# 26 spare products on TensorE between the last groups of the first normalisation of a convolution-attention-STU kernel

## The chip, the cores and the metric

The kernel runs on all 8 cores of one Trainium2 chip, cores 0 to 3 on one die and 4 to 7 on the other. The metric is the device time in microseconds (us) of the slowest core. The cores work on independent data: each image of the batch of four goes to two cores, which both compute the first layer and the attention for the whole image and then each the even or the odd tokens of the last part. No core waits for another.

## The reference

```python
x = x + _L0_conv_ref(_gn(x), ...)          # involution: a 7x7 kernel per pixel and group, dilation 2
t = _to_tokens(x)                          # (4, 4096 tokens, 128 channels)
t = t + _L1_attn_ref(_ln_t(t), ...)        # 4 heads, causal attention in windows of 64 tokens
t = t + _L1_ffn_ref(_ln_t(t), ...)         # spectral filters (STU): long convolutions by 16 filters
x = _from_tokens(t, x)
```

`_ln_t` is a layer norm over the 128 channels of every token:

```python
def _ln_t(v, eps=1e-5):
    m = jnp.mean(v, axis=-1, keepdims=True)
    s = jnp.var(v, axis=-1, keepdims=True)
    return (v - m) / jnp.sqrt(s + eps)
```

The change concerns the first of the two `_ln_t`, the one ahead of the attention.

## The kernel before

Everything is written out by hand: each engine (TensorE is `pe`, ScalarE `act`, VectorE `dve`, GpSimd `pool`, SyncE `sp`) has its own list of instructions, and semaphores with counted waits tie the lists together. A block of the program ends when all engines have come to its end. An engine works strictly through its list.

**The block in question** holds the involution of the first layer and the first normalisation. `X` holds the image as 128 channels (partitions) by 4096 tokens. The involution goes in four units of eight rounds (`unit`, `r` from 0 to 7). In the last unit the normalisation runs along with it, and five further rounds (`NORM_ROWS` is 13, so `r` = 8 to 12) finish it alone. The normalisation goes by 8 groups `c` of 512 tokens, and each group goes through these steps, one or two rounds apart:

- `to_rows(c)` on TensorE (line 673): four transposes of `X` into PSUM (`psR`), so that a token lies on a partition; in round `c + 2`.
- `count(c)`, `find(c)` on VectorE (lines 943 and 951): statistics of the four tiles.
- `take_root(c)` on ScalarE (line 765), in round `c + 3`.
- `normalise(c)` on VectorE (lines 956 and 961): reciprocal, and four operations from PSUM into `rows`; in round `c + 3`.
- `to_columns(c)` on TensorE (line 682): four transposes back into the PSUM bank `psB`; in round `c + 4`. It waits for `normalise(c)` and for `columns_out(c - 1)`, since there is one bank.
- `columns_out(c)` on ScalarE (line 769): from PSUM into `XN`; in round `c + 5`.

The order inside a round matters: ScalarE does `take_root(r - 3)` ahead of `columns_out(r - 5)`; VectorE does `count(r - 2)`, `normalise(r - 3)`, `find(r - 2)`; TensorE does `to_rows(r - 2)` ahead of `to_columns(r - 4)`. From round 8 on there is nothing but transposes left for TensorE: groups 6 and 7 to rows, groups 4, 5, 6 and 7 back to columns.

**The next block** begins with the attention on the first 512 tokens: TensorE makes the queries (`queries`, line 1356, 128 x 512 in f32), ScalarE moves them out (line 1701, ahead of which its table is loaded), then TensorE makes the keys (line 1362, same shape), the values (line 1373), a transpose for the largest filter (line 1486), a quarter of the scores (line 1391), the queries of the next 512 tokens, and the rest of the scores. The scores then go through ScalarE (line 1693), GpSimd (the mask, line 1322) and VectorE (row maxima, line 1873, and the subtraction, line 1875). VectorE meanwhile has a long reduction over the matrices (line 1910).

A product of two f32 operands stands in the trace as two records of MATMUL with the same shape, a transpose as one.

The psX bank used by the change, `psX[:, CH:CH + P]`, belongs to the windows of the involution; they are all read out of it (`t_out`, 16 for each of the four units) before round 8.

Of the kernel before, what the change touches and what calls it, by code (L numbers as in the profile page):

```python
# [32 lines left out]
P = 128  # L33
# [7 lines left out]
CH = 512  # L41
# [94 lines left out]
def program(nc, x, w_reduce, b_reduce, w_span, b_span, w_qkv, w_proj, b_proj,  # L136
# [6 lines left out]
    with top:  # L143
# [3 lines left out]
        def ps(name, shape, on):  # L147
            return on.enter_context(nc.psum_tensor(name, shape, F32))

        def sem(name):  # L150
            return top.enter_context(nc.semaphore(name))
# [3 lines left out]
        ident = weights[:, 0]  # L155
        averager = weights[:, 1]
# [272 lines left out]
        with st1:  # L429
# [18 lines left out]
            psX = ps("psX1", [P, 2 * CH], st1)  # L448
# [3 lines left out]
            LAST_UNIT = 3  # L452


            NORM_ROWS = NCH + 5

            raw_in = [sem(f"raw_in{n}") for n in range(RAW)]
# [20 lines left out]
            t_out = sem("t_out1")  # L478
# [5 lines left out]
            UNITS = 4 * B  # L484
# [28 lines left out]
            with nc.Block() as block:  # L513
# [73 lines left out]
                def _(pe):  # L587
# [79 lines left out]
                    def to_rows(c):  # L667
                        pe.wait_ge(o_out, 2 + 4 * LAST_UNIT + c // 2 + 1)
                        if c >= 3:
                            pe.wait_ge(normed, c - 2)  # L670
                        for i in range(TILES):
                            lo = c * CH + i * P
                            last = nc.tensor.transpose(psR[:, c % 3, i], X[:, 0, lo:lo + P], ident[:])
                        last.then_inc(rows_mm, 1)


                    def to_columns(c):
                        pe.wait_ge(normed, c + 1)
                        if c:
                            pe.wait_ge(back, c)  # L680
                        for i in range(TILES):
                            last = nc.tensor.transpose(psB[:, i * P:(i + 1) * P], rows[:, c % 2, i], ident[:])
                        last.then_inc(back_mm, 1)

                    def norm(r):
                        if 0 <= r - 2 < NCH:
                            to_rows(r - 2)
                        if 0 <= r - 4 < NCH:
                            to_columns(r - 4)


                    def unit(b, cl, another):
                        for r in range(8):
                            if r < 7:
                                windows(b, cl, r + 1)
                            elif another:
                                windows(b, cl + 1, 0)
                            involve(b, cl, r)
                            if cl == LAST_UNIT:
                                norm(r)  # L700
                            if another:
                                if r == 1:
                                    reduce(b, cl + 1)
                                for g in MADE[r]:
                                    kernels(b, cl + 1, g)
# [5 lines left out]
                    for cl in range(4):  # L711
                        unit(B - 1, cl, cl < LAST_UNIT)
                    for r in range(8, NORM_ROWS):
                        norm(r)

                @block.scalar
                def _(act):
# [16 lines left out]
                    def reduced(b, d):  # L734
                        u, _, cl = shifted(b, d)
                        act.wait_ge(w_mm, WS * u + 1)
                        nc.scalar.activation(red[0:3 * CR, cl % 2], psW[0:3 * CR, cl % 2], ACT.Identity,
                                             bias=bred_n[:]).then_inc(r_hi, 1)
# [32 lines left out]
                    def norm(r):  # L771
                        if 0 <= r - 3 < NCH:
                            take_root(r - 3)
                        if 0 <= r - 5 < NCH:
                            columns_out(r - 5)

                    def unit(b, cl, another):
                        for r in range(8):
                            if r < 7:
                                windows_out(b, cl, r + 1)  # L780
                            elif another:
                                windows_out(b, cl + 1, 0)
                            if cl == LAST_UNIT:
                                norm(r)
                            if another and r == 1:
                                reduced(b, cl + 1)
                            row = 8 * cl + r
                            for k in range(min(WEIGHS, WEIGHS * row // WEIGH_ROWS), min(WEIGHS, WEIGHS * (row + 1) // WEIGH_ROWS)):
                                weigh(k // 2, k % 2)
# [5 lines left out]
                    for cl in range(4):  # L795
                        unit(B - 1, cl, cl < LAST_UNIT)
                    for r in range(8, NORM_ROWS):
                        norm(r)

                @block.vector  # L800
                def _(dve):
# [163 lines left out]
                    def norm(r):  # L965
                        if 0 <= r - 2 < NCH:
                            count(r - 2)
                        if 0 <= r - 3 < NCH:
                            normalise(r - 3)
                        if 0 <= r - 2 < NCH:  # L970
                            find(r - 2)

                    def unit(b, cl, another):
                        for r in range(8):
                            if cl < LAST_UNIT and r in COSINES[cl]:
                                cosines(sum(map(len, COSINES[:cl])) + COSINES[cl].index(r))
                            if another:
                                if r == 1:
                                    reduced_low(b, cl + 1)
                                for g in MADE[r]:  # L980
                                    kernels_out(b, cl + 1, g)
                            if r % 2:
                                add(b, cl, r // 2)
                            if cl == LAST_UNIT:
                                norm(r)
# [13 lines left out]
                    for cl in range(4):  # L999
                        unit(B - 1, cl, cl < LAST_UNIT)  # L1000
                    for r in range(8, NORM_ROWS):
                        norm(r)
# [19 lines left out]
        with st2:  # L1022
# [218 lines left out]
            UNITS = 8  # L1241
# [10 lines left out]
            t_out = sem("t_out")  # L1252
# [865 lines left out]
def build_program():  # L2118
    nc = bass.Bass("TRN2", target_bir_lowering=False)
    shapes = {"x": [P, T], "w_reduce": [CR, P], "b_reduce": [CR], "w_span": [GC * TAPS, CR], "b_span": [GC * TAPS],  # L2120
              "w_qkv": [3 * P, P], "w_proj": [P, P], "b_proj": [P], "sigma": [NK], "filters": [P, PIECES, VK],
              "m_u": [P, NE, AR * P], "m_raw": [P, M_CHUNKS, 2, NE, M_COLS], "log_weights": [NE], "gumbel": [NE],
              "flags": [FLAGS]}
    ins = {n: nc.dram_tensor(n, shape, F32, kind="ExternalInput").ap() for n, shape in shapes.items()}
    out = nc.dram_tensor("out", [P, HALF], F32, kind="ExternalOutput").ap()
    program(nc, **ins, out=out)
    return nc
# [38 lines left out]
```

## Time and profile before

| | us |
|---|---|
| median of 3 runs | 518.15 (516.83 to 518.55) |
| the profiled execution, its time | 523.29 |
| its span, slowest core (core 1) | 521.7 |
| spans of its other cores | 506.7 to 514.4 |

The span is the time from the first to the last instruction of a core. The rows shown below are of this one profiled execution, of its slowest core unless another is named. "PEclk" is the mean TensorE clock that was granted in a stretch: 1.00 is 2.4 GHz, 0.50 is 1.2 GHz. In a timeline a row is a run of like instructions of one line: start, time from the first start to the last end, engine, line and operation, output and inputs, shapes, number of instructions, and in brackets how long the engine was idle ahead of it and which instruction's end it then waited for. TensorE's rows overlap by the time that its pipeline takes to drain, so "busy" on TensorE is not its share of peak.

### The profile page before, as it was taken

How to read it: one execution, taken by the hardware profiler on the slowest of the kernel's cores; microseconds unless marked ns; L12 is line 12 of the kernel's file. 1: busy time of each engine (PE TensorE's matmuls, PEld its weight loads, DVE VectorE, ACT ScalarE, POOL GpSimd, SP SyncE). 2: the span in 40 equal slices, each digit the busy share in tenths (PEclk: the TensorE clock that was granted, in tenths of full speed). 3: DMA queues.
4: the chain of work that ended last, by engine and by line, in shares of the span. 5: the costliest groups of instructions: out<-in, count | busy, mean ns of one | idle time of the engine just before them, and what ended most of it. 6: DMA issues, size and time to landing. Idle time of an engine off the chain costs nothing.

```text
span 521.7 us, 15556 instructions; the slowest of 8 cores (506.7 to 521.7 us)
## 1 busy us (share of the span) xinstructions
PE 422.4 (81%) x6127; PEld 323.6 (62%) x6127; DVE 345.6 (66%) x577; ACT 280.6 (54%) x438; POOL 147.0 (28%) x151
## 2 busy tenths in 40 slices
PE   0235886978785598898748998799999999999997
PEld 0124674757574255455535433388888888888876
DVE  4688384867578378748784884867777777777602
ACT  0343572848643356556445982656666666666512
POOL 7389058685420055111200794000000000000000
PEclk9995798999888599989987999689999999999999
DMA  5400042333200001959995455989979899980002
GB/s 146 111 22 1 3 131 77 111 98 89 80 3 2 22 1 32 285 175 271 279 168 121 163 198 155 154 160 170 175 167 171 166 165 171 181 178 10 1 0 82
DMA packets 50338, 61.25 MB, mean 117 GB/s; under 512 B 6650, under 2 KB 45148, under 8 KB 47964
## 3 DMA queue, kind: packets, MB, share of 16 engines
q1 hardware_dynamic: 50268, 60.27, 50.6%
q8 instruction: 50, 0.82, 0.7%
q14 instruction: 20, 0.16, 0.1%
HBM read 40.33 MB, written 19.92 MB: 115 GB/s over the span
## 4 chain that ended last, share of the span: by engine, by line
PE 47%; DVE 8%; issue 5%; ACT 4%; DMA 1%; SPq 1%; POOL 0%; DVEq 0%; ACTq 0%; POOLq 0%
PE psZT L1633 24%; PE psS L1615 5%; PE psZT L1615 3%; PE psZT L1654 2%; PE psS L1497 2%; PE psZT L1356 1%; PE psZT L1438 1%; DVE shared L2097 1%; DVE red L1873 1%; PE psS L1391 1%; PE psZT L1407 1%; PE psS L1555 1%; PE psZT L1373 1%; DVE red L1880 1%; DVE f_m L1947 1%
## 5 line engine op out<-in xcount | busy, mean ns | idle before, releaser
L1633 PE MATMUL psZT<-shared,M 128*128 128x256 f16 x1152 | 141.7, 274 | 0.6 <-DVE shared L2097 0.6
L1633 PEld LDWEIGHTS psZT<-shared,M 128*128 128x128 f16 x1152 | 112.8, 98 | 15.7 <-issue 1.3
L2097 DVE SCALAR_TENSOR_TENSOR shared<-psS,scales,shared 128x1024 f16<-128x1024 f32 x64 | 81.3, 1281 | 32.2 <-ACT shared L1837 32.2
L1837 ACT ACTIVATE shared<-psS,scales 128x1024 f16<-128x1024 f32 x64 | 70.8, 1115 | 47.9 <-PE psS L1615 34.4
L2097 DVE SCALAR_TENSOR_TENSOR shared<-psZT,scales,shared 128x1024 f16<-128x1024 f32 x32 | 41.0, 1282 | 15.4 <-ACT shared L1837 15.3
L744 ACT ACTIVATE win<-psX 100x512 f32<-100x512 f32 x64 | 35.0, 593 | 23.5 <-PE psX L641 23.5
L1837 ACT ACTIVATE shared<-psZT,scales 128x1024 f16<-128x1024 f32 x32 | 35.7, 1115 | 22.0 <-PE psZT L1615 16.2
L1322 POOL TENSOR_SCALAR_AFFINE_SELECT shared<-shared 64x1024 f32<-64x1024 f32 x16 | 18.8, 1177 | 86.6 <-ACT shared L1693 85.9
L641 PE MATMUL psX<-weights,strip 128*100 128x128 f32 x256 | 39.2, 300 | 4.8 <-issue 2.5
L1615 PE MATMUL psS<-filt_room,U 96*128 96x256 f16 x256 | 39.9, 280 | 2.7 <-DMA U<-ufreq 2.2
L904 DVE COPY wide<-psW 100x1024 f32<-100x1024 f32 (+1 forms) x32 | 33.9, 1087 | 8.8 <-PE psW L625 7.3
L641 PEld LDWEIGHTS psX<-weights,strip 128*100 128x100 f32 x256 | 30.8, 141 | 7.7 <-issue 6.2
L625 PE MATMUL psW<-red,taps 98*128 98x64 f16 x512 | 22.5, 205 | 13.7 <-DVE wide L904 7.0
L553 POOL TENSOR_TENSOR M<-M 128x512 f32<-128x512 f32 x16 | 23.0, 1437 | 37.9 <-ACT M L756 37.9
L659 PE MATMUL psM<-wide,win 100*32 100x32 f32 x2048 | 26.5, 203 | 7.0 <-issue 4.5
L659 PEld LDWEIGHTS psM<-wide,win 100*32 100x32 f32 x2048 | 22.4, 115 | 14.4 <-issue 14.3
L1615 PEld LDWEIGHTS psS<-filt_room,U 96*128 96x128 f16 x256 | 25.2, 99 | 8.5 <-issue 4.9
L625 PEld LDWEIGHTS psW<-red,taps 98*128 98x128 f16 x512 | 19.5, 105 | 15.7 <-issue 15.0
L1615 PE MATMUL psZT<-filt_room,U 96*128 96x256 f16 x128 | 20.1, 280 | 2.2 <-DVE shared L2097 2.2
L1391 PEld LDWEIGHTS psS<-shared 32*64 32x64 f32 x512 | 8.0, 140 | 19.2 <-issue 19.0
L608 PE MATMUL psW<-strip,wrT 128*96 128x256 f32 x32 | 12.1, 538 | 8.3 <-POOL strip L543 8.3
L915 DVE SCALAR_TENSOR_TENSOR X<-psM,span_m,X 128x256 f32<-128x256 f32 x32 | 15.4, 481 | 5.1 <-PE psM L659 3.3
(242 smaller groups left out, 734.8 us busy)
## 6 DMA issues: line engine op xcount, KB each, us to landing
filt<-filt_room SPq DMA_DIRECT2D x16, 768.0 KB, 8.5
filt_room<-filt SPq DMA_DIRECT2D x48, 256.0 KB, 5.8
raw<-m_raw SPq DMA_DIRECT2D x16, 512.0 KB, 4.2
filt_room<-filt SPq DMA_DIRECT2D x48, 128.0 KB, 5.1
ufreq<-shared SPq DMA_DIRECT2D x48, 128.0 KB, 2.1
U<-ufreq SPq DMA_DIRECT2D x48, 128.0 KB, 3.1
U<-ufreq SPq DMA_DIRECT2D x48, 64.0 KB, 3.5
X<-x SPq DMA_DIRECT2D x4, 512.0 KB, 7.7
```

The costliest lines, as they stand in the source:

```text
L553: nc.gpsimd.tensor_tensor(half_m[:, n % 2], part[:, 0:2], part[:, 2:4], ALU.add).then_inc(paired, 1)
L625: last = nc.tensor.matmul(psW[:, (cl + 1 + g) % 2, at * BLKS:(at + 1) * BLKS], taps_all[:, tap:tap + P], red[:, cl % 2, at * BLKS:(at + 1) ...
L641: last = nc.tensor.transpose(psX[0:WINP, nb * P:(nb + 1) * P], flat[:, nb, 40 * r:40 * r + WINP], ident[:])
L659: last = nc.tensor.matmul(bank[32 * ct:32 * ct + 32, :, r % 2 * 4:r % 2 * 4 + 4, nb * 4:nb * 4 + 4], win[:, r % 2, nb, 32 * ct:32 * ct + 3 ...
L744: nc.scalar.activation(win[:, r % 2, 4 * half:4 * half + 4].rearrange("p n c -> p (n c)"), psX[0:WINP, half * CH:(half + 1) * CH], ACT.Cop ...
L904: nc.vector.tensor_copy(band[:, cl % 2, :, g, 0:mine], src[:, :, 0:mine]).then_inc(w_out, 1)
L915: nc.vector.scalar_tensor_tensor(out=xv, in0=psM[:, q % 2, g * 256:(g + 1) * 256].rearrange("p (m x) -> p m x", m=8), scalar=span_m[:, 4 + ...
L1322: nc.gpsimd.affine_select(out=rows, in_=rows, compare_op=ALU.is_ge, fill=NEG, base=0, pattern=[[0, NPAIR * HEADS], [-1, WIN]], channel_mul ...
L1615: last = nc.tensor.matmul(slots_c[n % SLOTS_C][:, wl * COLS:(wl + 1) * COLS], U[0:ROWS_UF, s, w, q * P:(q + 1) * P], moving, start=True, s ...
L1633: last = nc.tensor.matmul(psZ[:, s, 0:2 * XS], M[:, mh, q, k * P:(k + 1) * P], Y[:, s, yh, q, 2 * k:2 * k + 2].rearrange("p r x -> p (r x) ...
L1837: nc.scalar.activation(dst, src, ACT.Copy, scale=scales[:, 0:1]).then_inc(y_hi, 1)
L2097: nc.vector.scalar_tensor_tensor(out=low, in0=src, scalar=scales[:, 0:1], in1=high, op0=ALU.mult, op1=ALU.subtract).then_inc(y_lo, 1)
```

## The change

In rounds 8, 9, 10 and 11 TensorE makes 5, 5, 8 and 8 extra products, each the f32 identity (128 x 128) by the constant matrix `averager` (128 x 128), into a part of `psX` that nothing reads. They stand between `to_rows` and `to_columns` of the round, and the first of a round waits on `t_out`. Nothing else changes.

```diff
+            RESTS = {8: 5, 9: 5, 10: 8, 11: 8}
...
+                    def keep_busy(n):
+                        if n:
+                            pe.wait_ge(t_out, 16 * UNITS)
+                        for _ in range(n):
+                            nc.tensor.matmul(psX[:, CH:CH + P], ident[:], averager[:], start=True, stop=True, skip_group_check=True)
+
                     def norm(r):
                         if 0 <= r - 2 < NCH:
                             to_rows(r - 2)
+                        keep_busy(RESTS.get(r, 0))
                         if 0 <= r - 4 < NCH:
                             to_columns(r - 4)
```

TensorE's list from `to_rows(6)` in round 8 to the keys of the attention, before (673 is `to_rows`, 682 `to_columns`, 1356 the queries, 1362 the keys; the branches are the end and the start of a block):

```order
L673 MATMUL psW<-weights,X 128x128 x4
L682 MATMUL psW<-weights,wide 128x128 x4
L673 MATMUL psW<-weights,X 128x128 x4
L682 MATMUL psW<-weights,wide 128x128 x12
L513 UNCONDITIONAL_BRANCH
L1350 UNCONDITIONAL_BRANCH
L1356 MATMUL psZT<-XN,weights 128x512
L1362 MATMUL psZT<-XN,weights 128x512
```

The same stretch of the changed kernel, where lines are three or twelve further on (676 is `to_rows`, 685 `to_columns`, 694 the spare product):

```order
L676 MATMUL psW<-weights,X 128x128 x4
L694 MATMUL psX<-weights 128x128 x5
L685 MATMUL psW<-weights,wide 128x128 x4
L676 MATMUL psW<-weights,X 128x128 x4
L694 MATMUL psX<-weights 128x128 x5
L685 MATMUL psW<-weights,wide 128x128 x4
L694 MATMUL psX<-weights 128x128 x8
L685 MATMUL psW<-weights,wide 128x128 x4
L694 MATMUL psX<-weights 128x128 x8
L685 MATMUL psW<-weights,wide 128x128 x4
L516 UNCONDITIONAL_BRANCH
L1362 UNCONDITIONAL_BRANCH
```

The four `to_columns` of rounds 8 to 11 now each have spare products ahead of them; the lists of the other engines are as they were.

## Rows read from the trace of the kernel before

**Rows 1.** The page: its first line, and the chain that ended last, by engine.

```profile
span 521.7 us, 15556 instructions; the slowest of 8 cores (506.7 to 521.7 us)
...
PE 47%; DVE 8%; issue 5%; ACT 4%; DMA 1%; SPq 1%; POOL 0%; DVEq 0%; ACTq 0%; POOLq 0%
```

**Rows 2.** Stretches of core 1: length, PE busy (records), PEclk, DMA share, GB/s.

```profile
156.00:162.00 6.00, 3.95 (x147) 1.00 0.02 4
162.00:166.00 4.00, 1.27 (x9) 0.84 0.00 0
...
180.00:184.00 4.00, 4.00 (x35) 0.50 0.01 4
184.00:188.00 4.00, 3.87 (x73) 0.85 0.00 0
...
216.00:220.00 4.00, 1.66 (x73) 0.92 0.81 239
```

**Rows 3.** Timeline of TensorE, core 1, round 8 to the attention's second 512 tokens.

```profile
162.59 0.60 PE L673 MATMUL psW<-weights,X 128*128 128x128 f32 x4
165.79 1.08 PE L682 MATMUL psW<-weights,wide 128*128 128x128 f32 x4 [2.60 <-ACT XN L769]
166.67 1.06 PE L673 MATMUL psW<-weights,X 128*128 128x128 f32 x4
168.48 1.09 PE L682 MATMUL psW<-weights,wide 128*128 128x128 f32 x4 [0.75 <-ACT XN L769]
171.71 1.09 PE L682 MATMUL psW<-weights,wide 128*128 128x128 f32 x4 [2.15 <-ACT XN L769]
173.64 1.09 PE L682 MATMUL psW<-weights,wide 128*128 128x128 f32 x4 [0.84 <-ACT XN L769]
175.73 2.04 PE L1356 MATMUL psZT<-XN,weights 128*128 128x512 f32 x2 [1.00 <-PEq L513]
179.89 2.04 PE L1362 MATMUL psZT<-XN,weights 128*128 128x512 f32 x2 [2.12 <-ACT shared L1701]
181.86 1.98 PE L1373 MATMUL psZT<-weights,XN 128*64 128x64 f32 x32
...
184.51 1.46 PE L1356 MATMUL psZT<-XN,weights 128*128 128x512 f32 x2
...
186.81 1.10 PE L1362 MATMUL psZT<-XN,weights 128*128 128x512 f32 x2
187.84 1.15 PE L1373 MATMUL psZT<-weights,XN 128*64 128x64 f32 x32
```

**Rows 4.** Timeline of VectorE, core 1, the same stretch.

```profile
167.84 0.89 DVE L943 BATCH_NORM_STATS2 bn_ln<-psW 128x6 f32<-128x128 f32 x4 [0.44 <-PE psW L673]
...
171.89 1.37 DVE L961 TENSOR_SCALAR wide<-psW,mv,rstd 128x128 f32<-128x128 f32 x4 [0.53 <-DVE rstd L956]
...
184.45 4.40 DVE L1910 TENSOR_REDUCE rng<-matrices 128x1 f32<-128x4096 f32 x1
...
190.80 1.20 DVE L1873 TENSOR_REDUCE red<-shared 128x16 f32<-128x1024 f32 x1
```

**Rows 5.** Timeline of ScalarE, core 1, end of the block and start of the next.

```profile
174.82 0.60 ACT L769 ACTIVATE XN<-psW 128x512 f32<-128x512 f32 x1 [1.33 <-PE psW L682]
177.85 1.28 ACT L1701 ACT_TABLE_LOAD   x1 [2.43 <-PE psZT L1356]
```

**Rows 6.** Timeline of TensorE, core 1, at the end of the kernel.

```profile
508.12 1.46 PE L1654 MATMUL psZT<-inv,wave 128*128 128x256 f32 x6
509.41 0.49 PE L1646 MATMUL psZT<-weights,matrices 128*128 128x128 f32 x3
```

**Rows 7.** Timeline of TensorE, core 4, columns of groups 6 and 7.

```profile
167.79 1.09 PE L682 MATMUL psW<-weights,wide 128*128 128x128 f32 x4 [1.59 <-ACT XN L769]
169.71 1.09 PE L682 MATMUL psW<-weights,wide 128*128 128x128 f32 x4 [0.84 <-ACT XN L769]
```

**Rows 8.** A stretch of core 2, all its 15 records transposes; columns as in rows 2.

```profile
255.40:259.40 4.00, 1.84 (x15) 1.00 0.93 264
```

## The prediction

> **What bounds the kernel now.** I read the page first: core 1 is the slowest, and TensorE holds 47% of the chain that ended last [rows 1]. Most of that lies behind 300 us, where the change does nothing. What counts here is the end of the first normalisation and the start of the attention, so I cut TensorE's time there into stretches and looked at its clock. From 156 to 162 us it is granted in full, 3.95 us busy of 6. From 162 to 166 it is busy 1.27 of 4 and the mean clock is 0.84: it has gone from 2.4 to 1.2 GHz inside the stretch. From 180 to 184 it is still 0.50, with TensorE busy throughout; 0.85 from 184 to 188 says that it comes back after 1.2 us of that stretch (0.15 x 4 / 0.5), at 185.2 [rows 2]. So the last rounds of the normalisation and the first products of the attention run at half clock, without a pause of TensorE above 2.60 us ahead of the fall [rows 3].
>
> Next the timeline: who waits for that? In rounds 8 to 11 the columns of groups 4 to 7 start at 165.79, 168.48, 171.71 and 173.64, each released by ScalarE's `columns_out` (line 769) [rows 3]. That chain hangs mainly on VectorE, which works almost without a break and waits once for TensorE: 0.44 us for the rows of group 7, slow at half clock [rows 4]. Behind the last group the queries start at 175.73; ScalarE loads its table for 1.28 us only when they are done [rows 5], and the keys start at 179.89. From the keys on, TensorE has no pause and everyone waits for it [rows 3].
>
> **The change, part by part.** It removes nothing and adds 26 f32 products, 52 records of 128 columns.
>
> *Price of one spare product.* The trace has no f32 product of 128 columns by 128. The nearest: six records of 256 columns start at 508.12 and the next instruction at 509.41, that is 0.215 us a record [rows 6]; a spare product is two records of 128, the same number of columns, 0.215 us. The other end is a quarter of the keys' 512 columns, start to start 187.84 - 186.81 = 1.03 us, so 0.26 us [rows 3]. I take 0.215, since it is a steady stream of back-to-back records as the spare ones are: five are 1.08 us, eight are 1.72. At half clock it is twice that, 0.43 (the keys' quarter there: (181.86 - 179.89) / 4 = 0.49 [rows 3]).
>
> *Where they lie, core 1, at full clock.* Round 8: behind the rows of group 6, which end at 163.19; they are through by 164.3, and the columns of group 4 can't start before 165.79. Cost nothing, cover 1.5 us. Round 9: behind the rows of group 7, which at full clock end near 166.9; through by 168.0, the columns of group 5 come at 168.48: cover 0.5 us. Round 10: the eight start 0.43 us behind the start at 168.48 (four transposes at half a 256-column record each) and are through at 170.63. The columns of group 6 now come at 171.71 - 0.44 = 171.27, since VectorE's wait of 0.44 is gone: cover 0.64. Round 11: the eight start at 171.27 + 0.43 = 171.70 and end at 173.42. Without them the columns of group 7 could start at about 172.8: `normalise(7)` ended at 171.89 + 1.37 = 173.26, now at 172.82 [rows 4], and ScalarE is done with group 6 by about 172.7. So the last eight stand on the path, for 0.6 us. Cover is gone there by the design of the round, whatever the clock does.
>
> *What the held clock gives back.* The columns of group 7 start at 173.42 and take 0.63 instead of 1.09; `columns_out` then ends 0.07 + 0.60 later, at 174.72. Before it ended at 174.82 + 0.60 = 175.42 [rows 5]. First term: -0.70 us on core 1. On core 4 VectorE had no such wait: columns of group 6 at 167.79, the eight until 167.79 + 0.43 + 1.72 = 169.94, against 169.71 [rows 7], +0.23, and -0.46 from the faster transposes: -0.23. Second term: the queries at full clock take 1.10 instead of 2.04 (as the keys do at 186.81 [rows 3]): -0.94. All of it passes on, since ScalarE's table load starts when the queries end.
>
> Third term: keys to scores. Before, from the keys' start to the next queries is 184.51 - 179.89 = 4.62 us, all at half clock; the same list at full clock is 1.03 for the keys, about 1.08 for the values, and half of the rest (a transpose and 16 records of scores, 0.67 before), 2.6 in all. The next queries lose another 0.35. If the clock stayed full this would be -2.35. I don't think that it does. From the end of the group 7 columns (174.05) to the keys (178.25) TensorE is busy for 1.10 us of 4.2, with pauses of 1.0 and 2.1 us. Both like stretches of before ended in a fall: 1.27 busy of 4 (162 to 166) and 1.66 of 4 (216 to 220, mean clock 0.92) [rows 2]. After a fall the clock comes back only under unbroken work: before, 5.3 us after the keys' start. Bounds for the low stretch behind the keys' start: 0 and 5.3 us, worth -2.35 and 0, 0.44 us each. I take 3.5 us, nearer to the upper end, since the fall comes late, at or just ahead of the keys, but it is the same unbroken work that has to bring it back: -0.8.
>
> The sum: -0.70 - 0.94 - 0.80 = -2.4 on core 1, -0.23 - 0.94 - 0.80 = -2.0 on a core like 4; I take -2.2. The profiled execution would go from 523.29 (span 521.7 and 1.6 around it) to 521; it is 5 us above the median, all of it in core 1's span, so I put the difference on the median: 518.15 - 2.2 = 516.0. What arrives at 190.80 as the row maxima of the scores [rows 4] starts a chain in which everything depends on what is ahead; I expect the gain to reach the end whole.
>
> **A rule against the trace.** In the four microseconds from 255.4 on core 2 all 15 records are transposes, TensorE is busy for 1.84 us, and the clock stays at 1.00 [rows 8]. The Trainium skill (TensorE: Matmul & The Clock Gate, Part 4, PE-mode transpose) says that the full clock doesn't engage for transposes, as they don't count as TensorE being busy in the same way. By row 8 the transposes of each round help the spare products to hold the clock, and the sum is the -2.2 above; by the rule the spare products would be alone, which is the first rival below. The trace speaks against the rule here.
>
> **The rivals.** (1) *The fives don't hold the clock*: it falls near 165 as before, and the spare products of rounds 9 and 10 run at 0.43 us. Round 9: 167.73 + 2.16 = 169.9 against 168.48, +1.4. Round 10: 169.9 + 0.85 + 3.44 = 174.2 against 171.71, +2.5 in all. By then TensorE has worked for 8 us nearly unbroken and the clock comes back: 174.2 + 0.43 + 1.72 = 176.3 against 173.64, +2.7. Then -0.46, -0.94 and -0.80 as above: +0.5, 518.7, no measurable change. For it: the rounds offer only 1.9 us of work in 2.7 to 3.2. Against it: rows 8, and 156 to 162 with 3.95 of 6. By the Trainium skill's rule on transposes this would be the case. (2) *The clock stays full through the table load too*: -0.23 to -0.70, -0.94, -2.35, so about -3.8, 514.4. For it: the longest single pause falls from 2.60 to 2.1 us. Against it: the two like stretches above. VectorE's 4.40 us reduction, begun right behind the values [rows 4], would still leave that room, as it moves with them. (3) *Slower*: the clock is low when round 10 begins and stays low through round 11, so that both eights and their transposes are paid at half clock on the path: 174.2 + 0.85 + 3.44 = 178.5 against 173.64, +4.8, less 0.94 and 0.80: +3.1, 521.2. It decides from a fall ahead of 168.5 with no return by 174. Against it: 11 us of nearly unbroken work, where before about 5 brought the clock back. (4) *The gain is had and given back*: further on, falls as that at 219 come or not according to where the pauses lie, worth 1 to 2 us each on a single core, and the slowest core decides. 518.
>
> **How the numbers follow.** Forecast 0.52; rival (2) 0.15; rivals (1) and (4) 0.25; rival (3) 0.08. The forecast's own range, with the third term from 0 to -2.0 and the price of a product up to 0.26 (+0.4 in round 11), is -1.0 to -3.4. No change from a faster one can be told below 0.3%, 1.55 us. Faster: 0.40 of the forecast's 0.52, all of (2), 0.02 of (4): 0.57. Slower: (3) and 0.02 of (1): 0.10. Same: 0.33. The range goes down to just beyond (2), 513.7, and up past (1), 518.8.
>
> **What would show it.** In the new profile: clock 1.00 from 150 us until the last columns on every core; eights of 1.7 us; the second eight ending later than `normalise(7)`; the block's end 0.2 to 0.7 us sooner counted from the columns of group 4; queries of 1.1 us; a fall between the queries and the values, with keys at about 2 us; row maxima 2 to 2.5 us sooner. I am wrong if the clock is at 0.50 ahead of the block's end, if the keys run in 1.1 us on most cores, or if the gain at the row maxima isn't there at the end.

## The result and the profile after

| | before | changed |
|---|---|---|
| median, us | 518.55 | 514.79 (511.22 to 521.66, 7 runs) |
| ratio of the times, 95% interval | | 0.9887 (0.9844 to 0.9930) |
| profiled execution, spans of the cores | 506.7 to 521.7 | 503.2 to 513.3 |

By the ratio the kernel is faster by 1.1%, some 5.9 us (3.6 to 8.1 by the interval); 2.2 were forecast. The two medians of the table lie only 3.8 us apart. The change ran twice more with other kernels, and the ratios repeat: 0.9884 (0.9849 to 0.9919) and 0.9889 (0.9857 to 0.9920), with medians 6.5 and 5.8 us apart; so I go by some 5.9. In some executions of any of these kernels one die runs at a lower granted clock and takes longer, as in the profiled one of the kernel before (core 1: 521.7); the ratios leave such executions out. I read steps as means over the eight cores and add two further profiles of the kernel before.

The changed kernel's page, its first line and its chain by engine; they answer to [rows 1]:

```profile
span 513.3 us, 15664 instructions; the slowest of 8 cores (503.2 to 513.3 us)
...
PE 47%; DVE 8%; issue 4%; ACT 3%; SPq 2%; DMA 1%; POOL 0%; DVEq 0%; ACTq 0%; POOLq 0%
```

Stretches of core 1 of the changed kernel (length, PE busy and its records, PEclk, DMA share, GB/s), to be held against [rows 2]:

```profile
156.00:162.00 6.00, 4.49 (x152) 1.00 0.02 4
162.00:166.00 4.00, 2.18 (x18) 1.00 0.00 0
166.00:174.00 8.00, 7.02 (x60) 1.00 0.01 3
176.00:180.00 4.00, 1.88 (x4) 0.78 0.24 66
180.00:184.00 4.00, 4.00 (x85) 0.80 0.02 4
184.00:188.00 4.00, 3.69 (x97) 1.00 0.00 0
216.00:220.00 4.00, 4.00 (x61) 1.00 0.99 295
```

The clock is full up to 174; it falls once, between 176 and 184. TensorE's timeline on the same core (L694 is the spare product; 1368, 1374, 1385 are the queries, keys and values), which answers to [rows 3]:

```profile
163.46 1.28 PE L694 MATMUL psX<-weights 128*128 128x128 f32 x10
166.22 0.63 PE L685 MATMUL psW<-weights,wide 128*128 128x128 f32 x4 [1.48 <-ACT XN L781]
...
167.13 1.28 PE L694 MATMUL psX<-weights 128*128 128x128 f32 x10
168.90 0.63 PE L685 MATMUL psW<-weights,wide 128*128 128x128 f32 x4 [0.50 <-ACT XN L781]
169.37 1.95 PE L694 MATMUL psX<-weights 128*128 128x128 f32 x16
171.58 0.63 PE L685 MATMUL psW<-weights,wide 128*128 128x128 f32 x4 [0.26 <-ACT XN L781]
172.05 1.95 PE L694 MATMUL psX<-weights 128*128 128x128 f32 x16
173.83 0.60 PE L685 MATMUL psW<-weights,wide 128*128 128x128 f32 x4
175.44 1.10 PE L1368 MATMUL psZT<-XN,weights 128*128 128x512 f32 x2 [1.01 <-PEq L516]
178.66 2.05 PE L1374 MATMUL psZT<-XN,weights 128*128 128x512 f32 x2 [2.12 <-ACT shared L1713]
180.63 1.59 PE L1385 MATMUL psZT<-weights,XN 128*64 128x64 f32 x32
```

Only the last eight are on the path: there TensorE waits for nobody, and the columns of group 7 start 1.78 us behind the products' start. The queries take 1.10 us, but the keys 2.05: half clock again. VectorE's last normalisation and the first row maxima of the scores, core 1, for [rows 4]:

```profile
171.76 1.37 DVE L973 TENSOR_SCALAR wide<-psW,mv,rstd 128x128 f32<-128x128 f32 x4 [0.53 <-DVE rstd L968]
...
188.60 1.20 DVE L1885 TENSOR_REDUCE red<-shared 128x16 f32<-128x1024 f32 x1
```

And ScalarE's last columns and its table load, for [rows 5]:

```profile
174.53 0.60 ACT L781 ACTIVATE XN<-psW 128x512 f32<-128x512 f32 x1 [1.62 <-PE psW L685]
176.62 1.28 ACT L1713 ACT_TABLE_LOAD   x1 [1.49 <-PE psZT L1368]
```

To see where the 5.9 us are I cut the time from the columns of group 4 to the end at marks that both kernels have. The row maxima are the eight starts of VectorE's line 1873 (1885 in the changed kernel), one for each 512 tokens. Each number is a mean over the eight cores, worked out from the starts in the trace; "before" is the mean of three profiles of it (or of it with products at the very end), "changed" of three of the changed kernel.

| step, us | before | changed | difference |
|---|---|---|---|
| columns of group 4 to the queries | 9.62 | 9.23 | -0.4 |
| queries to keys | 4.16 | 3.21 | -0.95 |
| keys to the 1st row maxima | 10.63 | 10.47 | -0.2 |
| 1st to 4th row maxima | 28.70 | 28.40 | -0.3 |
| 4th to 5th row maxima | 15.27 | 13.18 | **-2.1** |
| 5th to 6th row maxima | 10.30 | 11.33 | +1.0 |
| 6th to 8th row maxima | 17.41 | 17.20 | -0.2 |
| 8th row maxima to the end | 252.76 | 251.98 | -0.8 |
| sum | 348.85 | 345.00 | -3.9 |

The first two rows, 1.3 us, are the mechanism forecast. The largest term, 2.1 us, stands 40 us further on, where no line was changed. The profiles' sum is smaller than the measured difference: over all runs that the ratios use, the mean of the eight spans fell by 5.5 and 5.1 us in the two repeats, and the profiles are single samples of that.

Core 1 before, TensorE's timeline (L1391 the scores, L1424 the values weighted by the probabilities):

```profile
217.60 0.33 PE L1391 MATMUL psS<-shared 32*64 32x64 f32 x5 [0.85 <-DVE filt_room L1940]
219.41 0.50 PE L1391 MATMUL psS<-shared 32*64 32x64 f32 x11 [1.49 <-issue]
...
272.73 1.28 PE L1424 MATMUL psZT<-shared 64*32 64x64 f32 x37 [4.55 <-issue]
```

After 5 of 16 equal products TensorE stands still for 1.49 us and waits for nothing that the profile shows; the clock then falls ([rows 2], 216 to 220). In the three profiles of the kernel before, pauses of this kind longer than 0.1 us lie, behind 170 us, at the 3546th, the 4159th and the 4279th record of TensorE's list of products, the first on 23 of 24 cores, and on four and two cores also at the 4400th and the 4514th. The changed kernel has them at numbers of the same series (3546, 3792, 4160, 4399), but its code stands 52 records further back in the list. The 3546th is now among L1436's (L1424 before), as on core 5 of the changed kernel:

```profile
208.86 0.87 PE L1436 MATMUL psZT<-shared 64*32 64x64 f32 x47 [0.88 <-issue]
209.66 0.37 PE L1403 MATMUL psS<-shared 32*64 32x64 f32 x16
...
222.33 0.33 PE L1403 MATMUL psS<-shared 32*64 32x64 f32 x3 [1.17 <-issue]
...
243.26 0.36 PE L1403 MATMUL psS<-shared 32*64 32x64 f32 x11 [0.89 <-issue]
```

There most of it is hidden, as VectorE still has the filters of line 1940 (1952 here) to make before the scores may start. Without a pause the scores wait for them for 0.85 us, as in the first line from core 1 above; behind a pause of 0.88 us they start at once. In the three profiles of the changed kernel 13 of 24 cores have no pause there. Up to 0.88 us (eight cores) it costs at most 0.2: the 4th and 5th row maxima are 12.93 to 13.13 us apart. What exceeds that counts, 13.41 and 13.68 us behind pauses of 1.15 and 1.42, and behind the one of 1.77 the clock fell and it is 16.96. In the scores nothing hides it: the maxima are 13.60 to 17.68 us apart on the 23 cores, and on 15 of 24 the clock fell there, in the changed kernel on one. Core 1 of the changed kernel has 12.93, and before (here) 17.67, its fall included:

```profile
218.67 1.21 DVE L1873 TENSOR_REDUCE red<-shared 128x16 f32<-128x1024 f32 x1
...
236.34 1.22 DVE L1873 TENSOR_REDUCE red<-shared 128x16 f32<-128x1024 f32 x1 [0.17 <-DVE f_m L1947]
```

### The profile page after: what moved, and what is told of

It is laid out like the page before. It is cut to its first block, busy times and chain, and to the rows that moved or that the text cites. A ratio compares the mean times of both kernels' runs of the same rounds, so it can differ in the third digit from the quotient of the medians.

```text
span 513.3 us, 15664 instructions; the slowest of 8 cores (503.2 to 513.3 us)
## 1 busy us (share of the span) xinstructions
PE 422.8 (82%) x6179; PEld 326.5 (64%) x6179; DVE 348.3 (68%) x577; ACT 280.5 (55%) x438; POOL 146.6 (29%) x151
## 4 chain that ended last, share of the span: by engine, by line
PE 47%; DVE 8%; issue 4%; ACT 3%; SPq 2%; DMA 1%; POOL 0%; DVEq 0%; ACTq 0%; POOLq 0%
PE psZT L1645 25%; PE psS L1627 5%; PE psZT L1627 3%; PE psZT L1666 2%; PE psS L1509 2%; PE psZT L1450 2%; PE psZT L1368 2%; PE psS L1403 1%; PE psZT L1419 1%; DVE shared L2109 1%; DVE red L1892 1%; ACT shared L1718 1%; PE psZT L1385 1%; DVE red L1885 1%; PE psZT L1374 1%
## 5 line engine op out<-in xcount | busy, mean ns | idle before, releaser
L644 PE MATMUL psX<-weights,strip 128*100 128x128 f32 x256 | 37.9, 293 | 5.4 <-ACT win L756 3.2
L2123 DVE SCALAR_TENSOR_TENSOR xo<-psZT,alive,xo 128x256 f32<-128x256 f32 x8 | 3.9, 484 | 22.2 <-PE psZT L1666 22.2
```

The lines of the kernel that those rows point to most:

```text
L644: last = nc.tensor.transpose(psX[0:WINP, nb * P:(nb + 1) * P], flat[:, nb, 40 * r:40 * r + WINP], ident[:])
```

## The experiments

"Record" means a record of a product in TensorE's list. Ratios are to the kernel before on the same chip, with their 95% interval.

**The work or the list.** The 26 products at their places, shrunk to 32 by 32 by one column: the list is as long as the changed kernel's, the work is gone.

```diff
-nc.tensor.matmul(psX[:, CH:CH + P], ident[:], averager[:], start=True, stop=True, skip_group_check=True)
+nc.tensor.matmul(psX[0:32, CH:CH + 1], ident[0:32, 0:32], averager[0:32, 0:1], start=True, stop=True, skip_group_check=True)
```

> The 26 spare products stay at their places but shrink to 32x32 by one column: the list of instructions is as long as in the change, the work is gone. This makes no difference to the output. Theory A (the held clock gives all of the gain, directly and by what follows): clock at 0.50 from the last rounds of the normalisation to behind the keys as before, time 518, ratio 1.00. Theory B (about 1.3 us of the gain comes from the clock, the rest from the 104 added instructions, which move the places at which TensorE's list is fetched): the block's end as before, TensorE's pause at its 3546th MATMUL in the transposed products (line 1436 there) and none above 1.5 us near 265 us, time about 515, ratio 0.993.

0.9934 (0.9908 to 0.9961). Nothing holds the clock. Core 3, stretches:

```profile
162.00:166.00 4.00, 3.88 (x34) 0.50 0.00 0
166.00:174.00 8.00, 5.47 (x33) 0.50 0.12 36
```

The queries run in 2.05 us and reach the keys after 4.16 us as before. Yet 0.7% of the change's 1.1% is there: the 4th and 5th row maxima are 13.25 us apart on average, and the pause at the 3546th record, on four of eight cores, again lies in L1436 (core 1 of this kernel):

```profile
216.09 0.87 PE L1436 MATMUL psZT<-shared 64*32 64x64 f32 x47 [1.15 <-issue]
```

So a good part of the gain doesn't need the products' work. By the middle of the intervals it is the greater part; their ends allow from a third to four fifths.

**The same work in fewer records.** The same 3328 columns as eight products of up to 512 columns (16 records).

```diff
-RESTS = {8: 5, 9: 5, 10: 8, 11: 8}
+RESTS = {8: (4, 1), 9: (4, 1), 10: (4, 4), 11: (4, 4)}
...
+for tiles in n:
+    nc.tensor.matmul(psX[:, CH:CH + tiles * P], ident[:], weights[:, 0:tiles], start=True, stop=True, skip_group_check=True)
```

> The same 3328 spare columns in 8 products of up to 512 columns instead of 26 of 128: 16 records of MATMUL added instead of 52. Theory A: the same as the change, ratio 0.989, clock full until the last columns. Theory B: the clock part of 1.3 us is there, the places of the fetches lie 36 records away from those of the change; the 3546th MATMUL is again a transposed product (line 1436), later ones differ, so between 0.990 and 0.997.

0.9917 (0.9889 to 0.9944). The clock is held and the columns of group 4 reach the keys in 12.37 us (changed 12.44, before 13.78). The 4th to 5th maxima stay at 15.05. The pause at the 3546th record lies in L1436 here too, 11 records ahead of the scores, on all eight cores; core 0:

```profile
216.70 0.41 PE L1436 MATMUL psZT<-shared 64*32 64x64 f32 x11 [1.46 <-issue]
217.07 0.38 PE L1403 MATMUL psS<-shared 32*64 32x64 f32 x16
```

Where it takes 0.65 us (two cores) the maxima are 12.98 us apart, where it takes 1.5 to 2.3 (six cores) 14.9 to 16.2. So the place alone isn't enough: the pause must also be shorter than what VectorE's lateness hides, and why it is longer with 16 added records than with 52 is open. This is the held clock without the gain further on; the mean of the eight spans fell by 3.6 us, more than the 1.4 in the block, and I can't place the rest.

**The list longer by one whole spacing.** The pauses are some 124 records apart, so 124 added records should bring them back to the code that they hit before.

```diff
+FILL = {8: 16, 9: 8, 12: 12}
...
+for _ in range(FILL.get(r, 0)):
+    nc.tensor.matmul(psX[0:32, CH:CH + 1], ident[0:32, 0:32], averager[0:32, 0:1], start=True, stop=True, skip_group_check=True)
```

> The change plus 36 products of 32x32 by one column in rounds 8, 9 and 12, so that TensorE's list is longer by 124 records of MATMUL instead of 52: near one whole distance between two of its pauses (124 to 125 records), so that they fall into the same work as before. Theory A: the gain stays, ratio 0.990 (0.5 to 1 us lost to the small products in round 12). Theory B: the clock part alone, less that loss: ratio 0.998, and the pause is back in the scores (line 1391 of before).

0.9980 (0.9947 to 1.0013): the gain is gone, although the block keeps it (12.58 us to the keys). Core 1, the timeline:

```profile
215.02 0.35 PE L1406 MATMUL psS<-shared 32*64 32x64 f32 x9 [1.21 <-issue]
...
257.27 1.11 PE L1495 MATMUL psZT<-weights,wave 128*128 128x128 f32 x4 [4.63 <-issue]
```

The pause is back in the scores (L1406 here), 16.7 us between the 4th and 5th maxima, and a later one takes 3.0 to 4.6 us on every core. 36 tiny products (72 records) undid nearly all that the 26 spare ones had brought; 0.7 us of it are lost ahead of the first row maxima.

**The gap ahead of the keys filled.** Eight more products between the first queries and the keys, where ScalarE loads its table.

```diff
+if st.s == -1:
+    for _ in range(8):
+        nc.tensor.matmul(psS[:, 0, 0:P], ident[:], averager[:], start=True, stop=True, skip_group_check=True)
```

> The change plus 8 spare products of 128 columns in TensorE's 2.1 us pause between the first queries and the first keys. Theory of the third term (the clock falls in that pause and takes back what the keys, values and scores could win): the clock stays full, keys in 1.1 us instead of 2.0, keys to first row maxima 8.9 us instead of 10.8, block to row maxima 2 us less than the change. If the row maxima are bound by VectorE's reduction of 4.40 us, 1 us or less. Time against before 0.985 by the first, 0.988 by the second; the 16 further records move the fetches again, by up to 1 us either way.

0.9840 (0.9803 to 0.9876). Core 1:

```profile
175.26 1.10 PE L1368 MATMUL psZT<-XN,weights 128*128 128x512 f32 x2 [1.00 <-PEq L516]
176.20 1.95 PE L1459 MATMUL psS<-weights 128*128 128x128 f32 x16
178.48 1.10 PE L1374 MATMUL psZT<-XN,weights 128*128 128x512 f32 x2 [0.33 <-ACT shared L1716]
```

No fall at all there on any core, keys in 1.10 us, and from keys to the first maxima 8.56 us in place of 10.47: 1.9 to 2.1 us. But the list is now 68 records longer, and a pause at the 4160th record takes 2.8 to 4.0 us: 6th to 8th maxima 20.8 in place of 17.2. In the profile nothing is left of it at the end (345.0 us from the columns of group 4, as in the change); the ratio is lower than the change's in its three series, within the intervals.

**Controls.** The kernel before, the change, and the kernel before with 26 tiny products at the very end of TensorE's list, which shift nothing ahead of them.

```diff
+for _ in range(26):
+    nc.tensor.matmul(psS[0:32, 0, 0:1], ident[0:32, 0:32], averager[0:32, 0:1], start=True, stop=True, skip_group_check=True)
```

> The kernel before itself once more, for a second profile of it and to see what an unchanged kernel measures: ratio 1.000 within its interval. Both theories: TensorE's pauses at its 3546th, 4159th and 4279th MATMUL, on most cores, clock at 0.50 from the last rounds of the normalisation to behind the first keys on all 8.

> The change itself once more, on the chip of the other runs: ratio near the 0.989 first measured, and a second profile. Both theories: clock full until the last columns, low between the first queries and the scores on all 8 cores; pauses at the 3546th, 3792nd and 4160th MATMUL.

> The kernel before with the 26 small products (32x32 by one column) at the end of TensorE's list, behind the last inverse product, where nothing waits for them: as much added as with the small products in the normalisation, but no instruction of the attention moves. This makes no difference to the output. Theory B (place in the list counts): ratio 1.000, pauses where before has them. If merely the number of instructions or a new build gave the 0.993: 0.993 again.

1.0000 (0.9960 to 1.0041), 0.9884 (0.9849 to 0.9919) and 0.9989 (0.9960 to 1.0019). 52 records behind all work are worth nothing; ahead of it, 0.7%.

**Both gaps filled, at three lengths of the list.** Wide products in the rounds and two in the gap, with tiny products in rounds 8 to 10 to set the length: 16, 8 or 32 of them (the last as 16, 8 and 8 in rounds 8, 9 and 10), 52, 36 or 84 records in all. The diff is against the wide kernel above.

```diff
+for _ in range(16 if r == 8 else 0):
+    nc.tensor.matmul(psX[0:32, CH:CH + 1], ident[0:32, 0:32], averager[0:32, 0:1], start=True, stop=True, skip_group_check=True)
...
+if st.s == -1:
+    for _ in range(2):
+        nc.tensor.matmul(psS[:, 0], ident[:], weights[:, 0:4], start=True, stop=True, skip_group_check=True)
```

> The rounds' spare columns in 8 wide products (16 records), two products of 512 columns in the pause between the first queries and keys (4 records), and 16 small products of 32x32 by one column in round 8 (32 records): TensorE's list is as long as the change's, 52 records more than before. If the pauses hang on the length of the list, they are those of the change (none above 1.5 us, against 3.3 to 4.0 at the 4160th MATMUL with 68 records), and with the clock held through the gap the time is that of the change less 2.2 us: ratio 0.980 or below. If length doesn't matter: the same as with eight spare products in the gap, 0.984.

> As the kernel with 16 small products, wide spare products and the pause behind the first queries filled, but with 8 small products: TensorE's list is 36 records longer than before instead of 52. If the length decides where the pauses fall: keys to first row maxima 8.6 us as in both kernels with that pause filled, and fourth to fifth row maxima between the 15.0 of 16 records and the 13.0 to 13.8 of 52, other steps unlike both. Time 0.980 to 0.992 of before.

> The same with 32 small products in rounds 8, 9 and 10: 84 records more than before. Keys to first row maxima 8.6 us; the pauses behind the 4150th MATMUL fall at other work than with 52 or 68. Time 0.980 to 0.998 of before, the higher the nearer to the 124 records at which most of the gain was lost.

0.9878 (0.9840 to 0.9915), 0.9816 (0.9762 to 0.9869) and 0.9881 (0.9822 to 0.9939). All three take 8.56 us from the keys to the first maxima on every core. With 52 records the pauses are the change's again (3792nd and 4160th record) and the ratio is the change's too (0.9884 in the same series). That missed what was expected, 0.980 or below: the 1.8 us that the profile has gained on the change by the first row maxima are gone at the end (344.8 us for both), and the mean of the eight spans is lower by 0.7 us only. With 36 records the mean pause behind 170 us is the smallest of the three, 1.0 us a core in all against 2.9 with 52, and the columns of group 4 reach the end in 341.9 us, against 345.0 for the change. With 84 the 4160th record pauses for 1.5 to 2.0 us on six cores.

**The writes moved.** SyncE writes the filters in four quarters of four transfers of 768 KB. Here the second quarter waits for the results of the third, in the kernel before and in the change.

```diff
-sp.wait_ge(filt_hi, 2 * (m + 1))
-sp.wait_ge(filt_lo, 2 * (m + 1))
+due = 3 if m == 1 else m + 1
+sp.wait_ge(filt_hi, 2 * due)
+sp.wait_ge(filt_lo, 2 * due)
```

> The kernel before, with the second quarter of the writes of the filters to memory (3 MB, running about 209 to 221 us) started together with the third, behind the third quarter's results. If TensorE's pause at its 3546th MATMUL is its list arriving late because the DMA engines are full, it goes (under 0.2 us) and the fourth to fifth row maxima take 13.0 us instead of 15.5: ratio 0.995 if nothing is lost later, and about 1.00 if the pauses at the 4159th and 4279th grow by as much, since more writes then lie in front of them. If the pause has nothing to do with the DMA engines, it stays and the ratio is 1.00.

> The change, with the second quarter of the filter writes started as late as the third. By full DMA engines: the pauses at the 3546th and 3792nd MATMUL shrink or move, the fourth to fifth row maxima stay at 13.0 since there the pause was harmless already, fifth to sixth 10.3 instead of 11.0; 0.987 to 0.990 of before.

1.0027 (0.9984 to 1.0070) and 0.9913 (0.9876 to 0.9949). Behind the 8th maxima the end comes later (255.7 us in the first, before 252.8), which takes the gain. The pauses moved too: at the 4159th and 4279th record none is left in the first kernel. At the 3546th 0.9 to 1.7 us remain on seven cores, where it was expected to go; the first quarter's writes still lie over it or end just ahead. In the second the 3546th and the 3792nd are gone and the 4160th takes 2.6 to 4.7 us on seven cores. Suggestive, but not a clean test.

**All writes late.** The clean form of the same question.

```diff
-sp.wait_ge(filt_hi, 2 * (m + 1))
-sp.wait_ge(filt_lo, 2 * (m + 1))
+sp.wait_ge(filt_hi, 8)
+sp.wait_ge(filt_lo, 8)
```

> The kernel before, where SyncE starts all 16 filter writes (768 KB each) only when the last quarter of the filters is there; before, they leave by quarters from about 206 us on. The DMA engines are then idle where TensorE's 3546th record of a product falls, and full some 35 us longer afterwards. Theory (TensorE pauses at fixed places of its own list, and they are long where the DMA engines are full): no pause at the 3546th record, fourth to fifth row maxima 13.0 to 13.5 us in place of 15.5; the pauses at the records numbered about 4159 and 4284 are as long as before or longer, since the writes now lie over them; the end is later than before because the writes are. Rival (the pause belongs to the list alone, whatever the DMA engines do): a pause of 0.9 to 1.7 us at the 3546th record, and 15 to 15.5 us between the maxima.

1.0439 (1.0399 to 1.0479), as the writes end later. Core 1, stretches:

```profile
205.00:214.00 9.00, 8.15 (x156) 1.00 0.01 2
214.00:220.00 6.00, 6.00 (x100) 1.00 0.01 3
```

and TensorE's timeline over the 3546th record:

```profile
212.03 1.10 PE L1424 MATMUL psZT<-shared 64*32 64x64 f32 x64
213.98 0.38 PE L1391 MATMUL psS<-shared 32*64 32x64 f32 x16 [0.85 <-DVE filt_room L1940]
214.28 1.12 PE L1356 MATMUL psZT<-XN,weights 128*128 128x512 f32 x2
```

With the DMA engines idle the list of the kernel before runs its 16 scores in one piece, on all eight cores, and the maxima are 12.94 us apart on each. The place of the pause is the list's, and whether this one shows hangs on the load of the DMA engines. The second half of the expectation missed: under the writes, now some 31 us later (core 1 starts them at 237.16, before at 206.38), only four cores pause at the 4159th record, up to 2.56 us, and none at the 4279th.

**The list alone at 36 records, the best version again, and the change beside them.** The first is the tiny products with 5, 5, 4 and 4 in the rounds; the second repeats the version with 36 records.

```diff
-RESTS = {8: 5, 9: 5, 10: 8, 11: 8}
+RESTS = {8: 5, 9: 5, 10: 4, 11: 4}
```

> The kernel before with 18 tiny products (32x32 by one column; 5, 5, 4 and 4 in the four rounds), so 36 more records in TensorE's list and no work that holds the clock. Theory (the length of the list is worth something by itself, and 36 records are a better length than 52): clock falls near 165 as before, fourth to fifth row maxima about 13.3 us, ratio to before 0.988 to 0.993. If 36 is worth no more than 52, the ratio is 0.993, as with the 26 tiny products. Rival (list length is worth nothing without the held clock): 0.998 to 1.002.

> The kernel with the eight wide spare products, two wide ones between the first queries and keys, and 8 tiny ones (36 records in all) once more. If what it gained over the change is its own: ratio to before 0.980 to 0.985, and 0.3% to 0.8% below the change in the same rounds. If it was a lucky chip: as the change, 0.987 to 0.990. First row maxima 8.5 us behind the keys on every core in both cases.

> The change itself, as the measure for the other kernels of these rounds: ratio to before 0.986 to 0.991, no pause at the 3546th record inside the scores, fourth to fifth row maxima 13.0 us.

0.9931 (0.9902 to 0.9961), 0.9884 (0.9835 to 0.9932) and 0.9889 (0.9857 to 0.9920). Two lengths of the list give the same 0.7%, in two series, without a product that holds the clock. The best version was not better than the change this time, though the mean of its eight spans was 2.0 us lower (506.8 and 508.8): its first maxima come 8.56 us behind the keys on all cores, but its slowest core lay 4.3 us above the mean, the change's 2.6. Whether it beats the change stays open; both beat the kernel before.

The whole, as mean of the eight spans over the runs that the ratios use, against the kernel before on the same chip:

| kernel | records added | clock held | gap filled | us |
|---|---|---|---|---|
| tiny products, 26 and 18 | 52, 36 | no | no | -4.5, -3.2 |
| wide products | 16 | yes | no | -3.6 |
| change, twice | 52 | yes | no | -5.5, -5.1 |
| change with 36 tiny | 124 | yes | no | -1.1 |
| gap filled | 68, 52, 84 | yes | yes | -7.6, -6.2, -6.0 |
| gap filled, twice | 36 | yes | yes | -9.7, -7.1 |
| tiny at the end | 52 behind all | no | no | -0.3 |

In the series that had both, the change lies 1.9 us below the 18 tiny products; the block's part is 1.3.

## Why the prediction was wrong in its size

The direction held and the median of 514.79 lies in the range; the size did not hold: 2.2 us forecast, some 5.9 measured. That the median lies in the range is in part luck, as most of the gain came from something that the forecast didn't have, and this series' medians lie 3.8 us apart against 6.5 and 5.8 in the repeats.

**The sum against the measured terms:**

- *Price of a product.* Forecast 0.215 us, eight in 1.72; measured 1.78 for eight, 0.22 each. The last eight end at 173.83 and `normalise(7)` at 171.76 + 1.37 = 173.13: 0.70 us on the path, forecast 0.6.
- *Clock through the rounds.* Held on all eight cores, as forecast; the earliest fall in the changed kernel is 3.3 us behind the start of group 7's last transpose. The kernel of tiny products falls as before, so it is the work. Rival (1) is out. By the Trainium skill's rule on transposes (TensorE: Matmul & The Clock Gate, Part 4) it would have been the case; the clock of 1.00 up to 174 us doesn't bear that out, though no run separates what the transposes did for it from what the spare products did.
- *First term.* Core 1 from the columns of group 4 to the end of `columns_out`: 9.63 before, 174.53 + 0.60 - 166.22 = 8.91 after: -0.72, forecast -0.70. The mean to the queries is -0.4 (forecast -0.7 and -0.23).
- *Second term.* -0.95, forecast -0.94.
- *Third term.* Mis-sized: -0.2 in place of -0.8. The fall came on 23 of 24 cores profiled, on 13 in the table load's pause and on 10 up to 1.5 us behind the keys' start. I gave it 3.5 us of low clock behind the keys' start; it lasted until 3.0 to 6.3 us behind it, on average 4.9, hardly different from the three profiles of before (3.0 to 6.0, on average 4.7). The core with no fall took 8.57 us, as all cores with the gap filled do: rival (2)'s price, 2.35, was nearly right (2.1), its case was not.
- *The gain at the first row maxima.* Forecast 2.0 to 2.5; it is 24.4 before and 22.7 to 23.2 after from the columns of group 4, so 1.2 to 1.7.

**The step that failed** is the one that closed the sum: "I expect the gain to reach the end whole", with nothing more to come. I priced the 52 records by the time in which they run. Their second effect I didn't look for: they shift TensorE's list against pauses which lie at fixed places of it. The pause at the 3546th record left the scores, where the attention's chain waited for it, for L1436, where VectorE was late anyway and hid up to some 0.85 us of it, and it came on 11 of 24 cores instead of 23; with the falls of the clock behind it that is 2.1 us between the 4th and 5th maxima. The kernels of tiny products put the whole effect at 3.2 to 4.5 us at the end, more than all that I had forecast, and the one with 124 records takes it back. The profile of before had it: "issue 5%" in the chain [rows 1], and the fall at 219 [rows 2], which rival (4) put down to where pauses happen to lie. It asked whether a gain would be lost there, not whether inserted records would move them, and took it for chance on single cores. Nor does a gain at the first row maxima simply reach the end: with the gap filled and the list as long as the change's, 1.8 us more there were nothing at the end of the profile.

*Not settled:* the +1.0 us between the 5th and 6th maxima (a pause of 0.9 to 1.24 us at the 3792nd record on most cores of the change, and hardly any there with 36 records), the 0.8 us behind the 8th maxima, the rest of the wide kernel's gain, why the pause at the 3546th record is long with 16 added records and mostly short or absent with 36 and 52, and falls of the clock near 190 to 198 us, on two to six cores of some profiles and on none of others with the same list.

## What to carry to other kernels

In a long unrolled list, each inserted or removed instruction moves everything behind it against the places where the engine has to pause; price that apart from the work, by a control with tiny instructions at the same places and one with them at the end. Look for pauses with nothing to wait for inside a run of equal instructions, number them, and see what code they would hit after the change, above all where the DMA engines are full. Filler holds the clock only if it also covers the pause just ahead of the work that is to be fast: the 2.1 us behind the table load needed the second filler, and how much of them reached the end hung on the list's length again.

## What the runs showed of the hardware

**Pauses at fixed numbers of the list.** In the 18 profiles, 144 cores, TensorE makes 1854 pauses over 0.1 us with nothing to wait for. All but five lie near one of a few record numbers, some 124 apart: the 575th (134 cores), 700th, 824th (all), 1321st, 1446th, 1571st, 1695th and so on to the 4279th and 4399th, and behind 170 us whatever code stands there. A product and its weight load are two instructions, so that is nearly 250. Up to the 2567th they pause for 0.1 to 2.6 us, then, but for one of 0.1 us, on no core until the 3546th. The page of before has, in its 40 slices of the span (DMA the engines' busy share in tenths), and among its queues:

```profile
DMA  5400042333200001959995455989979899980002
...
q8 instruction: 50, 0.82, 0.7%
```

The quiet stretch of the pauses, 145 to 205 us, is the quiet stretch of the DMA engines. The queue of kind "instruction" carries 50 packets in 0.82 MB, 16 KB each. One of them stands in core 1's 215 to 222 us of before, with the pause of 1.49 us, beside the writes:

```profile
q1 hardware_dynamic: 1837, 1.84, 88.0%
q8 instruction: 1, 0.02, 0.8%
...
filt<-filt_room SPq DMA_DIRECT2D x4, 768.0 KB, 8.2
```

I read this as the list being fetched by the same DMA engines as the data. The trace shows the packets themselves. The one of the kind "instruction" above runs from 217.18 to 218.11, and TensorE goes on at 219.41; in 1846 of the 1854 pauses it goes on 1.1 to 1.8 us behind the end of such a packet of its own core. The kernel with all writes late bears out the part of the load: no pause at the 3546th record on any of its cores, where the same list under the writes paused for 0.36 to 1.75 us on 23 of 24. The packet ahead of it starts when TensorE is at its 3431st to 3458th record there, and on those 23 cores at its 3496th to 3540th, later. How long a pause gets doesn't follow from the engines' share alone: core 1 of before pauses for 2.27 us from 139.11, with a share of 0.05 between 139 and 141, and later 13 of 24 cores of the change have none at the 3546th under the writes. The Trainium skill (Runtime: NRT & Kernel Launch, Instruction fetch mechanics) describes the mechanism: blocks of 16 KiB, 256 instructions, fetched by the sequencer through its own DMA queue, at a cost that is "mostly hidden". The packets' size and their own queue agree. "Mostly hidden" does not hold here: the cost was hidden between 150 and 205 us, but it was 2.27 us near 139, and up to 4.67 us with busy engines.

**The clock.** Pauses of 1.01 and 2.12 us around 1.10 us of queries ended in a fall on 23 of 24 cores; with the 2.12 cut to 0.33 by eight products it came on none of eight, and on none of 32 with two wide products in their place.
